# Idle products of TensorE as a thread of their own, a new order of the queues, and maxima split in three GpSimd operations

### Which function is being tuned?

```python
x = x + _L0_attn_ref(_layernorm(x))          # linear attention, 16 heads, cumulative sums
x = x + _L0_xattn_ref(_layernorm(x), ctx)    # softmax, 16 heads, 512 keys, mask      (stage p=1)
x = x + _L0_ffn_ref(_layernorm(x))           # 8 experts, the best 2 of them weighted
x = x + _L1_attn_ref(_layernorm(x))          # softmax, 16 heads, causal window of 128 (p=2)
x = x + _L1_xattn_ref(_layernorm(x), ctx)    # 8 heads, 512 keys, then its own feed-forward (p=3)
x = x + _L1_ffn_ref(_layernorm(x))           # ternary weights, gelu

# a softmax attention
scores = jnp.einsum('bhqd,bhkd->bhqk', q, k) / math.sqrt(HEAD_DIM)
scores = jnp.where(mask, -jnp.inf, scores)
attn = jax.nn.softmax(scores, axis=-1)
ctx = jnp.einsum('bhqk,bhkd->bhqd', attn, v)
```

### What does the change do?

- The idle products leave `exponentials` and become a thread of their own, `idle_products`, letter I, with 57 places in TensorE's list. Each goes into the bank of the next unit of scores, and waits until ScalarE has read that bank.
- `split_maxima` had a chain of four GpSimd operations: round to bf16, subtract, round, subtract. Now a part is the upper half of the float32, read as bf16 in place (cut off, not rounded): subtract, subtract, and one copy of the two upper halves, three operations. The maxima and their rests share one tile, `mx`.
- All four lists of turns are new. VectorE's preparation makes `own` ahead of the presets of K, and clears the selection tiles in six pieces, not two.

```diff
...
 PARTS_BEFORE = (None, 0, 3, 7)
 CTX_N = {1: 1, 3: 2}
 PREPARED = {of: i + 1 for i, of in enumerate(("idle", "V0", "tri", "ones", "V1", "identb", "V3", "select16", "first", "V2", "K2", "window", "ternary"))}
-DVE_PREPARED = {of: i + 1 for i, of in enumerate(("pair", "own_pair", "K1", "K3", "own", "select8"))}
+DVE_PREPARED = {of: i + 1 for i, of in enumerate(("pair", "own_pair", "own", "K1", "K3", "select8"))}
 K_LOADS = {1: 16 * 2 * PARTS, 3: 16 * PARTS}
...
 OWN_DVE, OWN_ACT = (0, 1), (2, 3)
-IDLE = 2
 ORDER = {
     "tensor":
-        "AAAKKAAKKAAAAAAAAAAAAABAAABAAAAXXXBXAXXXNXEXXEBEXBNXEEXEBBBBXEXENXVXEXEXNEXVXAEXEXEXEXEXNVVXXAEXAAEXEXNEAAAEEV"
-        "ENAEXAEAEVEEAANVEEAAEEAXXAXVXXNBEBNXEBEXXEVNBEEBNEEVVVABBAAABABAAAAXXBXXBXNXBBXEXEBXEXBENXEVXEEXXNEEXNEVNEXEEE"
-        "ANEEVVVVABBABBBBBBBXXAXXXXANXXEEAEENEEXEEVVBABABABEBNAABBBKBVBB",
+        "AAAKKAKKAAAAAAAAAAAAAAAAABAAAAAXXBXBXXXIXNXEEXBEXEIXBXNVXEKEBBXEXBENXBXEXEXENXEVXEXEXAEEXVVNXAEXAEAXEENXXAEAEA"
+        "ANVXEAEXAVEXAEAIEENAAEEAXEXAXEXVNXVXNXBEEXENEIBEVBNEVEEVIVBAIBIIABAIBIIIAIABAAIBAXIAXXBXBXXNBBEEXBXBXXEENXXEEV"
+        "ENEXXENEXXEENVEENVEEAVVVIBIIIABIBIIIIAIIBIBIBIBBIXXABXXXIXIXANXEEAENEIIEEEEVVBIIIBBIIXIIIBBIAIIVBAINIIAIEIIIIA"
+        "BBIIIBIBAB",
     "vector":
-        "PPPPPPPABABPPPPAAAPAKAKPAAAAAAAAPPAPPBAPAAXXXBXXXXNXBXXNXBXXXXXNXXXXNKXXXXKNXXXAXXAAXXNAAANAAXANAAAXXXAXNBXXNB"
-        "XBXNNBBABAABABBXXXXBBNXXXBXXXNBXXXNXXNNXNABBBBAAXXXXXXNKXXNNAAABXBBABBBAABBB",
+        "PPPPABABPPPAAAKPAPPKPAAPAAAAAAAPPPPAPPAPAPPPBAXXXXXXBNXBXXXXNBXXXXNXXXXNXXXKXXNAXXAXNAXXAANAAAXAXXANAAKXXAXXXN"
+        "XXNBXNNBBABABABABBXBXXXBBXNXBXXXXNBXKXNXXNXXNNABBBABAXXXXXXXNXNAAXBNBBABBABAABBB",
     "scalar":
-        "AAPAAAAKKPKAPKKKKKABAAAKBKAAKEBEEBEEBEPEEEBEEEEEEEAAEEAEEAEEEAEEEEAEAAEEAAEEAABEBEEEBEEEEBAAABAAPBBBABBEEEEBBE"
-        "EEEEEEEAKEEEEBABBBBBAAEEEEEEEEBABAEABBBBB",
+        "AAPAAAAKKKAKPPKKAKABKKAAKABAKEEBEEBEEEBEEEEPEBEEEEAEAEEAEEAEAEEAEAPAEEEAAEAEEAEBEEEEBEEEEABABAABABABBBBEBEBKEE"
+        "EEEEEEEEAEEEEBABBBBABAEEEEEEEEBBBBAABBABE",
     "gpsimd":
-        "PPPPABPPPPPPPPBPPKPPKKPPAABPNPPPANNPKPNPPPNPNPPPAPBPPNANPAPNNNBNKPPABAPNNPNNBNNPPBANPNPBAANABBBBAB",
+        "PPPPPABPPPPPPPPPPABKPPPKPPKKPAPNBPNNPBPNPAPPPPNNKPPPANANPPNANNNPBABNBANPNNPNNBABAPPNPNPPPAABBNBBAB",
 }
...
         V = [sb(f"V{p}", [P, TK if p in (1, 3) else TQ, HEADS[p], VW]) for p in range(4)]
         Q = [None] + [sb(f"Q{p}", [P, 8, S], BF16) for p in (1, 2, 3)]
         K = [None] + [sb(f"K{p}", [P, HEADS[p], S if p == 2 else SK], BF16) for p in (1, 2, 3)]
-        mx = [None] + [sb(f"mx{p}", [P, TQ, HEADS[p]]) for p in (1, 2, 3)]
-        max_rest = sb("max_rest", [P, 2, 4])
+        mx = [None] + [sb(f"mx{p}", [P, TQ, 2, HEADS[p]]) for p in (1, 2, 3)]
         nm = sb("nm", [P, 2, P], BF16)
         junk = sb("junk", [P, 2, SK], BF16)
         probs = sb("probs", [P, PROBS, 512])
...
                     pool.wait_ge(sem("max_used"), UNITS_TO[q + 1])
                     if q >= 2:
                         pool.wait_ge(sem("nm_turned"), q - 1)
-                    m, rest_ = mx[p][:, t, 4 * g:4 * g + 4], max_rest[:, q % 2, :]
+                    both = mx[p][:, t, :, 4 * g:4 * g + 4]
+                    upper = mx[p][:].bitcast(BF16)[:, t, :, 8 * g + 1:8 * g + 8:2]
                     halves = nm[:, q % 2, :].rearrange("p (r e) -> p r e", r=2)[:, :, MAX_AT:MAX_AT + 4 * PARTS]
                     if p == 3:
                         to = halves[:, 0].rearrange("p (j a) -> p j a", a=PARTS)
+                        both, upper = [v.rearrange("p k j -> p j k") for v in (both, upper)]
                     else:
                         to = halves.rearrange("p r (s a) -> p r s a", a=2 * PARTS)
-                        m, rest_ = [v.rearrange("p (s r) -> p r s", r=2) for v in (m, rest_)]
-                    link(G.tensor_copy(to[..., 0], m))
-                    link(G.tensor_tensor(rest_, m, to[..., 0], ALU.subtract))
-                    link(G.tensor_copy(to[..., 1], rest_))
-                    G.tensor_tensor(to[..., 2], rest_, to[..., 1], ALU.subtract).then_inc(sem("nm_ready"), 1)
+                        both, upper = [v.rearrange("p k (s r) -> p r s k", r=2) for v in (both, upper)]
+                    link(G.tensor_tensor(both[..., 1], both[..., 0], upper[..., 0], ALU.subtract))
+                    G.tensor_tensor(to[..., 2], both[..., 1], upper[..., 1], ALU.subtract).then_inc(sem("nm_ready"), 1)
+                    G.tensor_copy(to[..., 0:2], upper).then_inc(sem("nm_ready"), 1)
                     yield
             take_turns(ORDER["gpsimd"], {"P": prepare(), "N": split_maxima(), "K": context(), "A": tile(0), "B": tile(1)})
...
             def turn_maxima():
                 for q, (p, t, g) in enumerate(FOURS):
-                    pe.wait_ge(sem("nm_ready"), q + 1)
+                    pe.wait_ge(sem("nm_ready"), 2 * q + 2)
                     pe.wait_ge(sem("prepared"), PREPARED["identb"])
                     pe.wait_ge(sem(f"q_kept{t}"), 2 * p)
...
                     T_.transpose(bank(C[t]).bitcast(BF16)[:, 0:P], nm[:, q % 2, :], identb[:]).then_inc(sem("nm_turned"), 1)
                     yield
+            def idle_products():
+                pe.wait_ge(sem("prepared"), PREPARED["idle"])
+                for _ in range(ORDER["tensor"].count("I")):
+                    n = exp_units[0]
+                    pe.wait_ge(*((sem("probs_ready"), n - 1) if n >= 2 else (sem("first_probs"), 8)))
+                    mm(bank(EB[n % 2]), idle[:, 0:P], idle[:], start=True, stop=True)
+                    yield
+            exp_units = [0]
             def exponentials():
                 for n, (q, u) in enumerate(UNITS):
                     p, t, g = FOURS[q]
...
                         pe.wait_ge(sem("masks_ready"), 2)
                     dst = bank(EB[n % 2])
                     if u == 0:
-                        pe.wait_ge(sem("prepared"), PREPARED["idle"])
-                        for _ in range(IDLE):
-                            mm(dst, idle[:, 0:P], idle[:], start=True, stop=True)
                         pe.wait_ge(sem("q_shifted"), q + 1)
                     if p == 1:
...
                             ins = mm(dst[:, at:at + P], K[p][:, b, tile_of(kt)], Q[p][:, a, tile_of(t)],
                                      start=p == 3 and kt == 0, stop=True, skip_group_check=True)
                     ins.then_inc(sem("exp_scores"), 1)
+                    exp_units[0] = n + 1
                     yield
             def value_sums():
...
                 yield from layers(t)
             take_turns(ORDER["tensor"], {"A": tile(0), "B": tile(1), "K": context(), "X": maxima(), "N": turn_maxima(),
-                                         "E": exponentials(), "V": value_sums()})
+                                         "E": exponentials(), "V": value_sums(), "I": idle_products()})
         @block.scalar
         def _(act):
...
                     p, t, g = FOURS[q]
                     dve.wait_ge(sem("max_scores"), n + 1)
                     heads = heads_of(n)
-                    to = mx[p][:, t, heads[0]:heads[-1] + 1:2 if p == 2 else 1]
+                    to = mx[p][:, t, 0, heads[0]:heads[-1] + 1:2 if p == 2 else 1]
                     b = bank(MB[n % 2])[:, 0:width_of(n)]
                     if p == 1:
                         dve.wait_ge(sem("masks_ready"), 1)
...
                 ins.then_inc(sem("dve_prepared"), 1)
                 V_.scalar_tensor_tensor(own_pair[:], own_low[:, 0:4:2], -1.0, own_high[:, 0:4:2], ALU.mult, ALU.subtract).then_inc(sem("dve_prepared"), 1)
                 yield
+                link(V_.tensor_reduce(own[:], ident[:].rearrange("p (h e) -> p h e", e=8), AX.X, ALU.add))
+                V_.tensor_reduce(own4[:], own[:].rearrange("p (r i) -> p i r", i=4), AX.X, ALU.add).then_inc(sem("dve_prepared"), 1)
+                yield
                 dve.wait_ge(sem("dve_prepared"), DVE_PREPARED["pair"])
                 for m in range(2):
                     ins = V_.tensor_copy(K[1][:, m:8:2, :].bitcast(F32), pair[:, 0, 2 * m, :].bitcast(F32).unsqueeze(1).to_broadcast([P, 4, SK // 2]))
...
                     else:
                         done(ins)
                     yield
-                link(V_.memset(sel_k8[:], 0.0))
-                yield
-                link(V_.memset(sel_q8[:], 0.0))
-                yield
-                dve.wait_ge(sem("ident_ready"), 1)
-                link(V_.tensor_reduce(own[:], ident[:].rearrange("p (h e) -> p h e", e=8), AX.X, ALU.add))
-                V_.tensor_reduce(own4[:], own[:].rearrange("p (r i) -> p i r", i=4), AX.X, ALU.add).then_inc(sem("dve_prepared"), 1)
-                yield
+                for sel_ in (sel_q8, sel_k8):
+                    for part in range(PARTS):
+                        done(V_.memset(sel_[:, part], 0.0))
+                        yield
                 ident8 = ident[:].rearrange("p (a d) -> p a d", d=8)
```

(1 more changed line is left out.)

### What did one profiled run look like?

How to read it: one execution, slowest core, us unless ns; L and a number is a source line. 1 busy time by engine, 2 the same in 40 slices (tenths; PEclk the granted TensorE clock), 3 DMA queues, 4 the chain that set the end, 5 groups by cost and what they waited for, 6 DMA issues and landing times.

```text
span 181.5 us, 4022 instructions; the slowest of 8 cores (177.2 to 181.5 us)
## 1 busy us (share of the span) xinstructions
PE 139.3 (77%) x1433; PEld 95.6 (53%) x1433; DVE 111.7 (62%) x350; ACT 74.4 (41%) x163; POOL 69.5 (38%) x195
## 2 busy tenths in 40 slices
PE   0069995676999998999998397999954898586282
PEld 0047452443766755568754274876733576385181
DVE  6856597258977779753769759964323775532511
ACT  3046641413755535458543123675611356611010
POOL 6093830008285488073363133263701164020301
PEclk9999999559999999999999859999995699975555
DMA  5998253000018000000000000000000000000000
GB/s 122 194 270 280 82 146 114 0 0 2 4 43 161 4 5 0 4 0 4 0 4 0 2 0 2 4 0 5 0 4 0 0 0 4 0 0 0 2 18 14
DMA packets 3940, 6.77 MB, mean 37 GB/s; under 512 B 1032, under 2 KB 2960, under 8 KB 3728
## 3 DMA queue, kind: packets, MB, share of 16 engines
q1 hardware_dynamic: 3488, 6.04, 12.2%
q10 hardware_dynamic: 432, 0.46, 1.7%
HBM read 5.59 MB, written 0.92 MB: 36 GB/s over the span
## 4 chain that ended last, share of the span: by engine, by line
PE 57%; DVE 19%; issue 11%; POOL 8%; ACT 3%; POOLq 1%; DVEq 0%; ACTq 0%
PE ps L627 8%; PE ps L590 7%; PE ps L567 6%; PE ps L517 6%; PE ps L555 4%; DVE mx L1033 3%; PE ps L559 3%; POOL roots L324 3%; PE ps L684 2%; PE ps L758 2%; PE ps L617 2%; PE ps L470 2%; PE ps L703 2%; PE ps L485 2%; DVE stats L974 1%
## 5 line engine op out<-in xcount | busy, mean ns | idle before, releaser
L875 ACT ACTIVATE probs<-ps 128x512 f32<-128x512 f32 (+1 forms) x64 | 34.7, 571 | 21.9 <-PE ps L567 21.4
L324 POOL TENSOR_TENSOR roots<-mv,power 128x1 f32<-128x1 f32 x14 | 7.9, 565 | 59.7 <-DVE mv L976 59.6
L517 PE MATMUL ps<-K,Q 128*128 128x512 bf16 (+2 forms) x80 | 24.4, 353 | 3.9 <-DVE mx L1033 2.0
L1031 DVE CUSTOM_DVE_ANT_0 junk<-ps,maskq_add 128x512 bf16<-128x512 f32 x32 | 21.4, 689 | 5.5 <-PE ps L517 5.4
L567 PE MATMUL ps<-Q,K 128*128 128x128 bf16 x240 | 23.1, 219 | 0.6 <-ACT probs L875 0.5
L567 PEld LDWEIGHTS ps<-Q,K 128*128 128x128 bf16 x240 | 18.1, 98 | 9.2 <-ACT probs L875 0.9
L1033 DVE TENSOR_REDUCE mx<-ps 128x1 f32<-128x512 f32 (+2 forms) x32 | 18.9, 619 | 6.4 <-PE ps L517 6.2
L470 PE MATMUL ps<-ident,hn 128*128 128x128 f32 x10 | 3.8, 384 | 18.1 <-DVE hn L986 18.0
L826 ACT COPY hT<-ps 128x128 f32<-128x128 f32 x14 | 3.7, 265 | 32.4 <-PE ps L470 32.4
L590 PE MATMUL ps<-probs,V 128*32 128x128 f32 x480 | 16.0, 275 | 0.0
L450 POOL CAST nm<-mx 128x4 bf16<-128x4 f32 x20 | 3.9, 193 | 28.8 <-DVE mx L1033 15.2
(11 more groups left out here) (204 smaller groups left out, 286.0 us busy)
## 6 DMA issues: line engine op xcount, KB each, us to landing
W<-weights_dram SPq DMA_DIRECT2D x2, 512.0 KB, 11.5
W<-weights_dram SPq DMA_DIRECT2D x1, 896.0 KB, 11.0
k_store<-ctx_parts SPq DMA_DIRECT2D x6, 128.0 KB
rows<-rows_dram SPq DMA_DIRECT2D x1, 516.5 KB, 10.9
K<-k_store SPq DMA_DIRECT2D x2, 192.0 KB
K<-k_store SPq DMA_DIRECT2D x3, 128.0 KB, 5.9
K<-k_store SPq DMA_DIRECT2D x1, 384.0 KB, 4.8
cT<-ctxT_dram ACTq DMA_DIRECT2D x1, 256.0 KB, 3.1
```

The costliest lines, as they stand in the source:

```text
L324: G.tensor_tensor(roots[:, t, 0:1], mv[:, t, 2:3], power[:, 0:1], ALU.pow).then_inc(sem(f"root_ready{t}"), 1)
L517: ins = mm(dst[:, i * keys:(i + 1) * keys], Q[p][:, a, tile_of(t)], K[p][:, b, 0:keys], start=p != 2, stop=True, skip_group_check=True)
L875: A.activation(probs[:, n % PROBS, 0:width_of(n)], bank(EB[n % 2])[:, 0:width_of(n)], ACT.Exp, scale=SCALE[FOURS[q][0]]).then_inc(sem("pro ...
L1031: ins = V_.tensor_tensor_reduce(junk[:, n % 2, :], b, maskq_add[:, t, :], 1.0, NEG_EXP, ALU.add, ALU.max, to)
```

### What were the times without the change?

| | |
|---|---|
| time, median of 3 runs | 183.32 us (183.26 to 183.4) |
| profiled execution | 183.25 us |
| its span on the slowest core (core 1) | 181.5 us |
| spans of the 8 cores | 177.2 to 181.5 us |
| TensorE products, busy | 139.3 us (77%) |
| VectorE | 111.7 us (62%) |
| ScalarE | 74.4 us (41%) |
| GpSimd | 69.5 us (38%) |
| chain that ended last | TensorE 57%, VectorE 19%, issue 11%, GpSimd 8%, ScalarE 3% |

### Faster or slower?

Run time went down by 5.8%.

| | before | after |
|---|---|---|
| time, median | 183.29 us | 172.5 us (170.95 to 172.77) |
| ratio | | 0.942, 95% interval 0.933 to 0.952 |
| profiled execution | 183.25 us | 172.28 us |
| its span, slowest core | 181.5 us | 170.6 us |
| mean granted clock, median of the cores of each die | 0.886 and 0.904 | 0.960 and 0.954 |

The change saved 10.8 us. The last row of the table adds up, core by core, the stretches that the trace records at a granted clock of 0.5; the last stretch of a core is recorded to about 2 us past its last instruction, so all such figures here are a little high, alike in every kernel.

What follows compares the result with a forecast made beforehand. TensorE was taken to bound most of the middle, VectorE part of it, with TensorE at half clock after waits. 4 + 3.7 + 0.5 - 2.2 = 6 us off 183.3 gave 177.3 us, range 171.5 to 182.5 us.

Steps and rivals of the forecast that it cites:

- Idle products in waits hold the clock: Selections and last feed-forward layers: idle products in TensorE's waits keep its clock up, filling them in part; 3.7 us won.
- the 7.5 us: Selections in two stages, 1.5 us each, and four sets of eight products, about 1.1 us each, if the clock stayed up.
- Idle products taken out of the groups: Middle, groups of four heads: removing 40 idle products, 11.9 us busy, wins a third, 4 us, as VectorE bounds part too.
- a loss of 2.2 us: Idle products that outlast their wait, and waits of the new order, give back 2.2 us.
- The shorter split: Maxima's split on GpSimd: one of four 193 ns operations in a chain goes, 20 times, mostly hidden; 0.5 us won.
- The way to the other side: All four queues: engines wait in order, 17 further idle products delay norms' transposes without lifting the clock; 185 us, slower 0.14.

### Why the prediction had the direction right and the size too small

**What was measured.** The change took 10.8 us off (183.3 to 172.5 us); the forecast was 6 us off, 177.3 us, with a range from 171.5 to 182.5.

**The main cause.** Two parts of the change make the gain: the new order of the queues, and idle products that stand inside TensorE's waits and keep its clock up there. With the kernel's idle products taken out, the new order, with the new split and preparation, took 178.3 us where the old took 182.3: 4.0 us. The 57 idle products at their new places then brought 178.3 down to 172.5 us: 5.8 us, 3.0 of it by the 23 in the last stage. The remaining 1.0 us is what the old order gained by losing its 40 idle products (183.3 to 182.3), and that is within the noise (ratio 0.997, 0.993 to 1.001). Neither part works with the other's old half: the new order with two idle products ahead of each group took 182.7 us (ratio 0.998, 0.995 to 1.001), and the old order with the 57, each in front of the step that it stands in front of in the new order, 187.05 us. Places made for the old order were not tried, so it is open what idle products could gain there.

**Idle products in waits hold the clock, forecast 3.7 us, measured 5.8 us from a lower start.** The mechanism was right. The forecast took half of the 7.5 us that a clock kept up everywhere would give back, because the waits would be filled only in part. The 5.8 us are measured against the new order without idle products, where a core spent 47.2 us at half clock; with the 57 it was 17.1. The forecast started from the kernel before, with 38.0 us. At the same gain for each us of half clock, 5.8 for 30.1, those 20.9 us would be worth 4.0 us, an estimate and close to the forecast. A set of eight float32 products behind a wait of 2.30 us with no idle product in it took 2.07 us; behind the same wait with five in it, 1.16 us. The 7.5 us itself was read somewhat high, since 2.06 and 2.87 us hold the time in which the last product runs out and 0.90 and 0.67 us do not: by the starts, a set of eight gives back 0.95 us (1.85 less 0.90) and 24 selections 1.3 us (2.67 less two times 0.67), 6.5 us in all.

The Trainium skill, "TensorE: Matmul & The Clock Gate", section "What's actually happening", describes a gate with two rates, set by how busy the engine has been recently: "the default state is throttled, and activity releases the throttle." The traces agree: the granted clock is 1.0 or 0.5 in every record, and behind the long waits it is 0.5. The same page of the Trainium skill, section "Wait — 56ns, not 53.3ns?", gives 55.6 ns from one 128 column product to the next at the high rate. The trace before agrees: 12 selections in 0.67 us, 56 ns each. In a stretch at 0.5 it has 24 of them from 139.69 us to the start of the next product at 142.36, 2.67 us or 111 ns each.

**Idle products taken out of the groups, forecast 4 us, measured 1.0 us in the old order and 4.4 us in the new one.** The forecast took a third of their 11.9 us, since TensorE is busy 93% in the middle and VectorE bounds a part of it too. In the old order the kernel without them took 182.3 us. That 1.0 us is net: in the profiled executions it was 2.0 us ahead up to the last sums of values, and lost 0.6 us behind them, where the clock fell earlier. In the new order they cost 182.7 less 178.3, 4.4 us, and all of it before the sums of the windowed attention, where TensorE is dense; that it lacks the waits that hid them in the old order is argued from this, not shown. A busy share does not say what a piece of work costs: the same 40 products had a price from 1 us, not clear of the noise, to 4.4 us, by the order alone.

**The new order, forecast as part of a loss of 2.2 us, was a gain.** This is the step that failed. The 2.2 us had been booked for new waits and for idle products that outlast their wait, with nothing on the other side. The new order, split and preparation together gained 4.0 us where both kernels had no idle products, and 0.6 us, within the noise, where both had two ahead of each group; in neither case did they lose. In the profiled executions without idle products the gain is spread: 1.7 us up to the first shift of the queries (43.2 to 41.5), 3.7 us from there to tile B's sums of the windowed attention, and none after (22.2 and 23.6 us to the next sums, 22.9 and 23.5 us to the end). Part of the first 1.7 us is plain in the traces: GpSimd's first split stood behind a root, three casts and a memset and started at 42.66 us, and at 40.12 us with the new list. What of the rest comes from which turns, and what from VectorE's preparation, was not tried one by one.

**In the last stages the order earns its gain only with the idle products.** There it is slower by itself, by 1.4 us up to the sums and 0.6 us behind them. What it does is to put tile A's last layer into the wait for tile B's last two norms: 5.2 us in which TensorE does 24 products of tile A and 7 idle ones, and is idle 0.28 us ahead of tile B's transpose, not 4.72. With the idle products the stage from the last sums of values to the end takes 19.8 us, without them 23.5, in the old order 22.3.

**The shorter split, forecast 0.5 us, not settled.** The changed kernel with the old chain of four GpSimd operations took 172.94 us, 0.4 us more by the medians and 1.1 by the ratios, with overlapping intervals.

**What the sum owes to luck.** The parts are not independent, so what each term missed by depends on where one begins. With the idle products taken out first, their removal was 3.0 us too high (4 against 1.0), the held clock 2.1 us too low (3.7 against 5.8), and order and split together 5.7 us too low (0.5 less 2.2, against 4.0). With order and split changed first, these gave 0.6 us and the move of the idle products from the groups to their places 10.2 us (182.7 to 172.5), where the forecast had 7.7. Both ways the forecast is 4.8 us short; that 172.5 us lies inside its range, 1.0 us from the lower end, owes something to misses that offset each other.

**The way to the other side was partly real.** The forecast named an order that makes engines wait and idle products that delay the norms' transposes without lifting the clock, at about 185 us. The old order with the 57 came out near that, at 187.05 us, but its clock was lifted (30.2 us at half, not 44.5): from 150 us on 3.7 us of idle products lay on the chain that ended last, and the one long wait of 4.71 us had none. In the kernel after it is 0.6 us of idle products, from 145 us on. The time at half clock alone would have ranked this kernel well ahead of the one before.

### What carries over to other kernels?

An engine that waits can be kept at its high clock by idle work, but only if it stands inside the wait: count how many idle products the chain that ended last holds, not only how long the clock was low. Give them places of their own in the order, one by one, and place them anew when the order changes; the same 57 products were worth 5.8 us in one order and cost 4.7 us in another. If two independent tiles share an in-order queue, one tile's late work can go into the other's longest wait, with idle work in what is left. Here this paid only with both: without idle products the last stage took 22.9 us in the old order and 23.5 us in the new one, and 19.8 us in the new one with them.

### What did the runs show of the hardware that was not expected?

- In the old order the 40 idle products ahead of the groups cut the time at half clock from 44.5 to 38.0 us, and the kernel was no faster for it: 183.3 us with them and 182.3 without, a difference within the noise. They stood next to dense work; in the longest waits, such as the 4.72 us ahead of the last norm's transpose, there was none.
- The clock does not come back at once with the work: in the kernel before, 24 selections after a wait, back to back, ran from the first to the last at the half clock, 2.67 us from the first start to the next product's, 111 ns each, where 12 others took 0.67 us, 56 ns each.
- One long wait is enough: in the old order with the 57 idle products, after 4.71 us without a product, the next eight took 2.08 us instead of 1.05, though the clock had been full for over 20 us before.
- No long wait is needed either: in the kernel after, on core 0, the granted clock fell to 0.5 at 162.0 us, though from 152.2 us on TensorE never waited longer than 0.36 us at a time, and the eight products that ran across the fall took 1.79 us. Just before them it did eight products of one column and a transpose, and waited those 0.36 us.
